# Graph residual norm kernel: the looped program unrolled in groups of 4, 4, 4, 2 and 2 batches, with the gate divided out and the first LayerNorm deferred

## The chip, the cores and the metric

The kernel runs on one core of one Trainium2 chip. The metric is the device time of one execution in microseconds. A profiled execution adds a trace of every instruction. Engines: TensorE (PE, with its weight loads PEld), VectorE (DVE), ScalarE (ACT), GpSimd (POOL) and SyncE (SP), which issues most DMAs.

## What is computed

B = 16 batches, N = 512 nodes, D = 128 features, all in float32. The layer takes eight Euler steps of a graph equation, adds x, normalizes, then mixes a small convolution in, adds and normalizes again. Cut to what matters:

```python
h = einsum('bnd,ed->bne', x, fc_in_w) + fc_in_b
for _ in range(8):                       # dt = 1/8
    ax = einsum('nm,bmd->bnd', adj, h)
    f = sigmoid(alpha)[:, None] * 0.5 * (ax - h) + h @ w_eff - h + x
    h = h + dt * f                       # w_eff = (w * clip(d)) @ w.T
x = layernorm(x + h)                     # over D, eps 1e-5
p = softmax(relu(node_vec1 @ node_vec2), axis=1)
parts = [x]
for a in (adj, adj, p):                  # x times row sums, and once more
    s = sum(a, axis=1)[None, :, None]
    parts += [x * s, x * s * s]
out = layernorm(x + concat(parts, axis=2) @ W + b)
```

## The kernel before

The eight steps are one linear map. With A = gate * adj plus a diagonal (gate = 0.5 dt sigmoid(alpha), per node) and C = dt w_eff, the result is a double sum over powers of A on the node side and matrices R on the feature side. Nine powers of A (0 to 8) are split as i + 3j with i, j in 0..2, so that only A, A^2 and A^3 are needed, as their transposes A1T, A2T and A3T. For a batch the stages are:

- **y1, y2** (function `y`, lines 908 to 919): x times A1T and A2T, 12 matmuls of 512 columns each, into one of two banks `left`. ScalarE copies the high part (L388), VectorE the low part (L685).
- **R** (`inner`, lines 921 to 934), for each of 4 node tiles: x, y1 and y2 (transposed) times the matrices R, 9 matmuls of 384 columns into `right_pair`. They give the parts Z0, Z1 and Z2 for the powers j = 0, 1, 2. ScalarE copies Z2's high part and Z1 (L396, L398), VectorE adds x to Z0 (L693) and makes Z2's low part (L695).

Then come the outer stages, for a group of 4 batches at once, so 512 columns, for each node tile:

- **O1** (`outer`, lines 936 to 949): A3T times Z2, added to Z1 by VectorE (L702) and split into U's high part by ScalarE (L403) and low part by GpSimd (L497). **O2**: A3T times U, added to Z0 by VectorE (L738). That is h + x, and it goes into the first LayerNorm.
- **stat1, norm1, scale1**: VectorE's statistics (L707, L714), ScalarE's square root (L409), five small steps on VectorE for 1/sd and the bias with one Newton step (L721 to L730), and ScalarE's four scalings (L415). **T** (L958): four transposes of the normalized tile into `turn`, split by ScalarE (L427) and VectorE (L752).
- **W** (`mix`, lines 961 to 980), two halves of 2 batches, 12 matmuls each into a pair of banks and a tail: x2 times five weight matrices WP. VectorE adds the bias and the first three with their row sums (L764, L767), ScalarE scales the other two (L439), GpSimd adds them (L515, L519). **stat2, norm2, scale2**: the second LayerNorm, then a store of 4 batches of one node tile by SyncE (L283).

All matmuls of this kind keep float32 precision with three products of high and low parts, in the type fp32r (`three`, L248 to L250):

```python
pe.matmul(bank, weights[0], moving[0], start=first, stop=False)
pe.matmul(bank, weights[0], moving[1], start=False, stop=False)
return pe.matmul(bank, weights[1], moving[0], start=False, stop=last)
```

Small products (powers of C at L789 to L800, `fc` at L819 and L823, the softmax products `soft` at L899, the bias products at L890, all transposes) are plain float32.

Setup: adj comes in as 4 tiles of 256 KB, VectorE scales each by the gate and adds the diagonal (L547, L551), TensorE transposes them (L808), and ScalarE and VectorE split the result into A1T (L335, L557). A2 and A3 are products of A (split into `As`) with A1T and A2T. The gate row vectors for the bias (`vec`, `vback`, `vecT`, `gbias`), the softmax row sums (`soft`, four tiles) and the weights WP follow among the first batches' stages. The bias over nodes, g_bias, is added to Z0 by GpSimd (`base`, L505).

**Order.** The order of the work is written out by hand in three lists of stages, and every engine walks the same lists, taking the stages that it has a part in: FIRST (setup and the inner stages of batches 0 to 3), STEADY (the inner stages of group g beside the outer stages of group g - 1; a loop in hardware, three passes) and LAST (the outer stages of the last group alone):

```python
for stage in FIRST:
    ...
with engine.Fori(1, G) as g:
    for stage in STEADY:
        ...
for stage in LAST:
    ...
```

Each engine runs its instructions in order and waits on semaphores: a matmul stage waits until its bank is drained, so an eviction that is late in VectorE's list holds TensorE. The loop's first stage loads ScalarE's table for the square root (L453). SyncE loads alpha, adj, fc and bias, then x and xT of the first four batches, and then walks a loop of its own (L277 to L283), in which loads wait for buffers and stores for results.

## Time and profile before

| | |
|---|---|
| device time, median of 3 runs | 430.45 us (430.32 to 432.56) |
| span of the profiled execution, first to last instruction | 428.2 us |
| median above the span | 2.25 us |
| instructions | 6512 |
| mean granted clock of TensorE | 0.976 |
| TensorE, VectorE, ScalarE, GpSimd busy | 399.0, 247.9, 188.1, 133.5 us |
| HBM read, written | 10.20, 4.19 MB |

The span is the time from the first to the last instruction of one profiled execution; the execution as a whole takes a little longer, and its own device time is taken as that of the runs, since the profile gives only the span. Busy time is the union of the durations of an engine's instructions. Matmuls are pipelined: a matmul of 512 columns is shown as 0.39 us long, though the next one starts 0.23 us after it, so the distance of two starts tells what one costs. The granted clock is the share of TensorE's full clock of 2.4 GHz that it was given; 0.50 is 1.2 GHz.

### The profile page before, as it was taken

How to read it: one execution, taken by the hardware profiler on the slowest of the kernel's cores; microseconds unless marked ns; L12 is line 12 of the kernel's file. 1: busy time of each engine (PE TensorE's matmuls, PEld its weight loads, DVE VectorE, ACT ScalarE, POOL GpSimd, SP SyncE). 2: the span in 40 equal slices, each digit the busy share in tenths (PEclk: the TensorE clock that was granted, in tenths of full speed). 3: DMA queues.
4: the chain of work that ended last, by engine and by line, in shares of the span. 5: the costliest groups of instructions: out<-in, count | busy, mean ns of one | idle time of the engine just before them, and what ended most of it. 6: DMA issues, size and time to landing. Idle time of an engine off the chain costs nothing.

```text
span 428.2 us, 6512 instructions
## 1 busy us (share of the span) xinstructions
PE 399.0 (93%) x2015; PEld 345.9 (81%) x2015; DVE 247.9 (58%) x846; ACT 188.1 (44%) x494; POOL 133.5 (31%) x140
## 2 busy tenths in 40 slices
PE   4999999999999999997999999979999999999760
PEld 3779887759888898995888999967898999977760
DVE  5775263453235856682276666651557666828994
ACT  1633322244225545446235446462255555435754
POOL 1122202005521432355313253255113322740451
PEclk9999999998999999998999999998999999999986
DMA  6400101001100010223000102220000000010011
GB/s 222 143 2 1 51 0 50 2 2 47 51 0 2 0 53 0 75 73 101 0 0 0 50 0 73 73 90 11 0 0 0 1 24 24 2 51 0 2 50 49
DMA packets 15509, 14.71 MB, mean 34 GB/s; under 512 B 1380, under 2 KB 10852, under 8 KB 15480
## 3 DMA queue, kind: packets, MB, share of 16 engines
q1 hardware_dynamic: 15192, 14.33, 10.7%
q8 instruction: 9, 0.15, 0.1%
q14 instruction: 20, 0.16, 0.1%
q10 hardware_dynamic: 288, 0.07, 0.1%
HBM read 10.20 MB, written 4.19 MB: 34 GB/s over the span
## 4 chain that ended last, share of the span: by engine, by line
PE 83%; DVE 8%; issue 3%; ACT 2%; DMA 2%; POOL 1%; SPq 1%; DVEq 0%; ACTq 0%; POOLq 0%
PE left L248 13%; PE left L249 13%; PE left L250 13%; PE right_pair L248 8%; PE right_pair L249 8%; PE right_pair L250 8%; PE wide L248 3%; PE wide L249 3%; PE wide L250 3%; DVE res L767 2%; DMA x_in<-in_x 2%; PE tail L250 1%; PE tail L249 1%; PE tail L248 1%; PE turn L958 1%
## 5 line engine op out<-in xcount | busy, mean ns | idle before, releaser
L515 POOL TENSOR_TENSOR adapt<-adapt 128x256 f32<-128x256 f32 x28 | 20.8, 742 | 88.6 <-ACT adapt L439 88.3
L693 DVE TENSOR_TENSOR Z<-right_pair,x_in 128x128 f32<-128x128 f32 x64 | 18.6, 290 | 51.2 <-ACT Z L398 51.2
L492 POOL TENSOR_TENSOR y0T_lo<-xt_in,y0T_hi 128x512 fp32r<-128x512 f32 x16 | 21.0, 1310 | 76.7 <-ACT y0T_hi L383 76.7
L396 ACT ACTIVATE Z_hi<-right_pair 128x128 fp32r<-128x128 f32 x64 | 17.4, 272 | 50.9 <-PE right_pair L250 50.9
L485 POOL TENSOR_TENSOR x_lo<-x_in,x_hi 128x512 fp32r<-128x512 f32 x16 | 20.7, 1291 | 56.3 <-ACT x_hi L375 56.3
L409 ACT ACTIVATE sd<-mv,eps_c 128x4 f32<-128x4 f32 x32 | 9.5, 297 | 58.1 <-DVE mv L714 58.1
L248 PE MATMUL left<-Z_hi,A3T_hi 128*128 128x512 f32 x64 | 26.6, 416 | 4.6 <-DVE Z L702 4.6
L439 ACT ACTIVATE adapt<-tail,a 128x256 f32<-128x256 f32 x56 | 23.4, 468 | 13.5 <-PE tail L250 13.5
L702 DVE TENSOR_TENSOR Z<-left,Z 128x512 f32<-128x512 f32 x16 | 10.9, 690 | 31.5 <-PE left L250 25.4
L415 ACT ACTIVATE outb<-res,nb,r 128x128 f32<-128x128 f32 x64 | 26.0, 482 | 5.9 <-DVE nb L730 5.9
L767 DVE SCALAR_TENSOR_TENSOR res<-wide,s,res 128x256 f32<-128x256 f32 x56 | 27.1, 484 | 2.0
L415 ACT ACTIVATE x<-x,nb,r 128x128 f32<-128x128 f32 x64 | 26.3, 486 | 1.7 <-DVE nb L730 1.6
L249 PE MATMUL left<-Z_lo,A3T_hi 128*128 128x512 f32 x64 | 26.7, 417 | 0.0
L250 PE MATMUL left<-Z_hi,A3T_lo 128*128 128x512 f32 x64 | 26.5, 414 | 0.0
L248 PE MATMUL left<-U_hi,A3T_hi 128*128 128x512 f32 x64 | 25.5, 398 | 1.0 <-POOL U_lo L497 0.7
L248 PE MATMUL left<-A1T_hi,x_hi 128*128 128x512 f32 x64 | 25.5, 398 | 0.5 <-POOL x_lo L485 0.5
L497 POOL TENSOR_TENSOR U_lo<-Z,U_hi 128x512 fp32r<-128x512 f32 x16 | 20.5, 1287 | 17.1 <-ACT U_hi L403 17.1
L248 PE MATMUL left<-A2T_hi,x_hi 128*128 128x512 f32 x64 | 25.7, 402 | 0.0
L249 PE MATMUL left<-U_lo,A3T_hi 128*128 128x512 f32 x64 | 25.3, 396 | 0.0
L250 PE MATMUL left<-U_hi,A3T_lo 128*128 128x512 f32 x64 | 25.3, 395 | 0.0
L249 PE MATMUL left<-A2T_lo,x_hi 128*128 128x512 f32 x64 | 25.2, 394 | 0.0
L249 PE MATMUL left<-A1T_lo,x_hi 128*128 128x512 f32 x64 | 25.2, 393 | 0.0
(215 smaller groups left out, 1185.9 us busy)
## 6 DMA issues: line engine op xcount, KB each, us to landing
x_in<-in_x SPq DMA_DIRECT2D x16, 256.0 KB, 2.8
xt_in<-in_xT SPq DMA_DIRECT2D x16, 256.0 KB, 3.3
out<-outb SPq DMA_DIRECT2D x16, 256.0 KB, 2.5
x<-in_adj SPq DMA_DIRECT2D x4, 256.0 KB, 4.1
wp<-in_W SPq DMA_DIRECT2D x1, 192.0 KB, 4.8
wp_more<-in_W SPq DMA_DIRECT2D x1, 128.0 KB, 4.9
wp<-in_W SPq DMA_DIRECT2D x1, 128.0 KB, 6.3
bias_out<-in_bout SPq DMA_DIRECT2D x1, 128.0 KB, 6.1
```

The costliest lines, as they stand in the source:

```text
L248: pe.matmul(bank, weights[0], moving[0], start=first, stop=False)
L249: pe.matmul(bank, weights[0], moving[1], start=False, stop=False)
L250: return pe.matmul(bank, weights[1], moving[0], start=False, stop=last)
L396: nc.scalar.activation(Z2[0][:, t, b * D:(b + 1) * D], bank[:, 2 * D:3 * D], ACT.Copy)
L415: return nc.scalar.activation(dst, src, ACT.Identity, bias=ln["nb"][:, u % 2, b:b + 1], scale=ln["r"][:, u % 2, b:b + 1])
L439: last = nc.scalar.activation(parts[:, m, :, :], tail_v[:, :, m * D:(m + 1) * D], ACT.Copy, scale=factor[:, u:u + 1])
L485: nc.gpsimd.tensor_tensor(xs[1][:, b % 2, :, :].rearrange("p t d -> p (t d)"), x_in[:, b, :], f32(xs[0][:, b % 2, :, :].rearrange("p t d - ...
L492: nc.gpsimd.tensor_tensor(yT[0][1][:, b % 2, :], xt_in[:, b, :], f32(yT[0][0][:, b % 2, :]), ALU.subtract).then_inc(xts_low, 1)
L497: nc.gpsimd.tensor_tensor(U[1][:, t, :], Z1[:, t, :, :].rearrange("p b d -> p (b d)"), f32(U[0][:, t, :]), ALU.subtract).then_inc(u_low, 1)
L515: nc.gpsimd.tensor_tensor(parts[:, 0, :, :], parts[:, 0, :, :], parts[:, 1, :, :], ALU.add).then_inc(adapt_sum, 1)
L693: v.tensor_tensor(Z0[:, t, b, :], bank[:, 0:D], x_in[:, b, t * D:(t + 1) * D], ALU.add).then_inc(inner_base, 1)
L767: v.scalar_tensor_tensor(r, pair[:, :, n * D:(n + 1) * D], factor[:, u:u + 1], r, ALU.mult, ALU.add).then_inc(mixed, 1)
```

## The change

The program is written without a loop, as one list ORDER of stages for 16 batches in groups of 4, 4, 4, 2 and 2. The inner stages of group g stand beside the outer stages of group g - 1, so the last list holds the outer stages of 2 batches (and the last mixing of the group before). In groups of 2, O1 and O2 take 256 columns, there are two transposes and one W half for each node tile.

```diff
-        FIRST = [("splitx", 0), ("AT",), ("C34",), ("A",), ("y1", 0), ("A2", 0), ("Rsum", 1),
...
+    SIZES = (4, 4, 4, 2, 2)
+        ORDER = FIRST + [stage for g in range(1, G) for stage in second(g)] + LAST
...
         def run(engine, stages):
-            for stage in FIRST:
...
-            with engine.Fori(1, G) as g:
...
+            for stage in ORDER:
                 if stage[0] in stages:
-                    stages[stage[0]](0, *stage[1:])
+                    stages[stage[0]](*stage[1:])
```

**The adjacency.** The host gives adj in tile order and also transposed, and alpha spread over 128 rows. With the gate divided out per node, the moving matrix of y1 is the transposed adj plus a diagonal `cog` = (1 - dt)/gate - 1 on it. The four transposed tiles are loaded first, behind alpha and x of batch 0; TensorE's transposes of adj go. A itself is scaled by ScalarE, which sums its rows in the same instruction, and its low part is made by GpSimd. xT is multiplied by 1/gate (`gi_row`) on GpSimd before its split, A3T is scaled by the gate in its eviction. Everything before the first LayerNorm is so carried as h divided by the gate, and eps is scaled per node to fit.

```diff
+                def at_diagonal(t):
+                    dve.wait_ge(adjT_loaded[t], 16)
...
+                    v.scalar_tensor_tensor(AT[:, t, t * P:(t + 1) * P], ident[:, :], cog[:, t:t + 1],
+                                           AT[:, t, t * P:(t + 1) * P], ALU.mult, ALU.add).then_inc(at_ready, 1)
...
+            def split_xT(n):
+                xt = xt_in[:, n % GB, :]
+                pool.wait_ge(xt_loaded[n % GB], 16 * (n // GB) + 16)
...
+                nc.gpsimd.tensor_tensor(xt, xt, gi_row[:, :], ALU.mult).then_inc(xts_scaled, 1)
+                pool.wait_ge(xts_high, n + 1)
...
-            def a_turned(g):
-                for t in range(NT):
-                    pe.wait_ge(a_ready, t + 1)
-                    for mt in range(NT):
-                        turned_a = pe.transpose((left + right)[mt][:, t * P:(t + 1) * P],
...
+            def power2():
                 for kt in range(NT):
+                    pe.wait_ge(a_low, kt + 1)
+                    for mt in range(NT):
...
+                    if kt == 0:
+                        c58()
+                    if kt == 1:
+                        fc()
```

**The first LayerNorm.** The feature matrices are centred (CP[0] is the identity minus 1/D, and w, WP and the bias have their row means taken off), so that h has mean zero and no mean is computed. It isn't scaled: T transposes h as O2's eviction leaves it, the mixing takes it unscaled, and the standard deviation `sd` enters only as a factor of the bias (`bias_c`) in the first mixing step and in the second LayerNorm's eps. Batch-norm instructions are replaced by a square on ScalarE and a sum on VectorE:

```diff
-            def scale1(g, u):
-                act.wait_ge(ln1_norm, NORM * (NT * (g - 1) + u + 1))
-                for b in range(GB):
-                    last = scale(LN[0], b, u, x2[:, u, b, :], x2[:, u, b, :])
...
+            def square1(g, u):
...
+                nc.scalar.activation(sq[:, 0, 0:nb, :], unit(h, g, u), ACT.Square).then_inc(sq1_done, 1)
...
+            def sum1(g, u):
...
+                v.tensor_reduce(ss[0][:, u, 0:nb], sq[:, 0, 0:nb, :], AX.X, ALU.add).then_inc(ss1_step, 1)
...
+            def deviation1(g, u):
...
+                v.reciprocal(inv[0][at], root[0][at]).then_inc(sd1_step, 1)
...
+                v.tensor_tensor(quo[0][at], var[0][at], inv[0][at], ALU.mult).then_inc(sd1_step, 1)
...
+                v.tensor_tensor(sd[0][at], quo[0][at], root[0][at], ALU.add).then_inc(sd1_step, 1)
...
+                if half == 0:
+                    dve.wait_ge(sd1_step, NORM1 * (q + 1))
                 dve.wait_ge(wide_made, at + 1)
-                v.tensor_tensor(r, pair[:, :, 0:D], bias_out[:, :, :], ALU.add).then_inc(mixed, 1)
+                for t in range(2):
+                    b = 2 * half + t
+                    last = v.scalar_tensor_tensor(unit(res, g, u)[:, b, :], bias_c[:, :], sd[0][:, u, b:b + 1],
+                                                  pair[:, t, 0:D], ALU.mult, ALU.add)
```

**Other parts.** x is no longer added to Z0 on VectorE (the identity is part of the matrices); for groups after the first, VectorE adds g_bias there instead, and GpSimd's `base` remains for group 0 alone. The softmax product puts high and low parts of node_vec1 and node_vec2 on 96 rows of one fp32r matmul; the bias product takes one matmul of 96 rows for each node tile instead of three. A2 is made with the four banks together, with the C5 to C8 and fc products between its quarters; the last softmax tiles and WP move into the list of group 1. Loads of x wait for the low part of the split alone.

```diff
-                pe.matmul(tail[:, :], nv1_in[:, t, :], nv2_in[:, :], start=True, stop=True).then_inc(z_made, 1)
+                pe.matmul(tail[:, :], nv_s[0][:, t * P:(t + 1) * P], nv_s[1], start=True, stop=True).then_inc(z_made, 1)
...
                 for t in range(NT):
-                    for j in range(I3):
-                        rows = 2 * NV if j else NV
-                        last = pe.matmul(wide[:, 1, t * D:(t + 1) * D], Vrow[0:rows, j, t * P:(t + 1) * P],
-                                         Qrow[0:rows, j, :], start=j == 0, stop=j == I3 - 1)
+                    last = pe.matmul(wide[:, 1, t * D:(t + 1) * D], Vrow[:, t * P:(t + 1) * P], Qrow[:, :],
+                                     start=True, stop=True)
```

The last list, as the change has it (L is the last group, of 2 batches):

```python
LAST = [("O1", L, 0), ("O1", L, 1), ("ss2", L - 1, 2), ("O1", L, 2), ("O1", L, 3), ("W", L - 1, 3, 0),
        ("nr2", L - 1, 2), ("O2", L, 0), ("sq1", L, 0), ("O2", L, 1), ("T", L, 0), ("ss1", L, 0),
        ("sq2", L - 1, 3), ("sq1", L, 1), ("O2", L, 2), ("sd1", L, 0), ("T", L, 1), ("ss1", L, 1), ("W", L, 0, 0),
        ...
        ("ss2", L, 1), ("sq2", L, 2), ("nr2", L, 1), ("ss2", L, 2), ("sq2", L, 3), ("nr2", L, 2), ("ss2", L, 3),
        ("nr2", L, 3)]
```

## Rows read from the trace of the kernel before

**Rows 1.** The page: busy us (share of the span) and instructions of each engine.

```profile
PE 399.0 (93%) x2015; PEld 345.9 (81%) x2015; DVE 247.9 (58%) x846; ACT 188.1 (44%) x494; POOL 133.5 (31%) x140
```

**Rows 2.** Windows: stretch, its us, engines' busy us (instructions), clock, DMA share, GB/s.

```profile
0.00:12.65 12.65, 6.05 (x22) 4.41 (x22) 6.76 (x18) 4.08 (x9) 2.94 (x10) 1.00 0.75 250
12.65:105.30 92.65, 91.96 (x441) 74.20 (x442) 48.16 (x146) 31.25 (x79) 14.89 (x13) 0.98 0.09 26
105.30:369.50 264.20, 259.64 (x1345) 232.09 (x1345) 152.99 (x528) 123.08 (x333) 95.34 (x95) 0.99 0.09 29
369.50:416.90 47.40, 41.37 (x209) 35.24 (x208) 34.41 (x129) 25.20 (x63) 18.30 (x22) 0.96 0.07 23
416.90:428.20 11.30, 0.02 (x1) 0.00 (x0) 5.56 (x28) 4.51 (x12) 2.05 (x3) 0.70 0.16 49
```

**Rows 3.** Waits of TensorE: who waited for whom, us in total, times, longest.

```profile
PE left L248 <- DVE Z L702: 4.6, 2, 2.3
PE wide L248 <- DVE res L767: 2.8, 1, 2.8
```

**Rows 4.** Timeline at a back edge: start, us, engine, line, [idle before <-releaser].

```profile
197.93 1.29 DVE L702 TENSOR_TENSOR Z<-left,Z 128x512 f32<-128x512 f32 x2 [3.00 <-issue]
198.67 0.50 PE L248 MATMUL left<-Z_hi,A3T_hi 128*128 128x512 f32 x1 [2.31 <-DVE Z L702]
...
200.23 0.63 PE L250 MATMUL left<-Z_hi,A3T_lo 128*128 128x512 f32 x1
```

**Rows 5.** Windows, columns as in rows 2: the stretches after the two back edges.

```profile
199.58:203.00 3.42, 3.42 (x10) 2.64 (x9) 0.00 (x0) 0.39 (x1) 3.19 (x3) 0.50 0.19 56
288.33:291.74 3.41, 3.41 (x9) 2.65 (x9) 0.26 (x1) 1.08 (x3) 3.30 (x3) 0.50 0.32 97
```

**Rows 6.** Timeline of TensorE: 512 columns, a softmax product, the bias products, 256 columns.

```profile
13.22 0.40 PE L250 MATMUL left<-A1T_hi,x_lo 128*128 128x512 f32 x1
13.45 0.39 PE L248 MATMUL left<-A1T_hi,x_hi 128*128 128x512 f32 x1
...
71.47 1.12 PE L899 MATMUL tail<-nv_in 10*128 10x512 f32 x2
72.53 0.40 PE L858 MATMUL wide<-A1T_hi,Vs 128*8 128x512 f32 x1
...
97.64 2.94 PE L890 MATMUL wide<-Qrow,x 4*128 4x128 f32 x24
...
399.74 0.28 PE L248 MATMUL tail<-WP_hi,x2T_hi 128*128 128x256 f32 x1
...
399.85 0.28 PE L249 MATMUL tail<-WP_lo,x2T_hi 128*128 128x256 f32 x1
```

**Rows 7.** The line that loads adj (L287): time to landing of its four DMAs.

```profile
DMA to landing us min/median/max: 3.8/4.1/4.5
```

**Rows 8.** Groups by shape: count, busy us, mean ns of one, idle before.

```profile
L375 ACT ACTIVATE x_hi<-x_in 128x512 fp32r<-128x512 f32 x16 | 10.0, 626 | 2.6 <-DMA x_in<-in_x 2.6
L415 ACT ACTIVATE outb<-res,nb,r 128x128 f32<-128x128 f32 x64 | 26.0, 482 | 5.9 <-DVE nb L730 5.9
L764 DVE TENSOR_TENSOR res<-wide,bias_out 128x256 f32<-128x256 f32 x28 | 11.6, 416 | 4.6 <-PE tail L250 4.1 <-ACT outb L415 0.3
L767 DVE SCALAR_TENSOR_TENSOR res<-wide,s,res 128x256 f32<-128x256 f32 x56 | 27.1, 484 | 2.0
L671 DVE TENSOR_REDUCE zmax<-outb 128x1 f32<-128x512 f32 x4 | 2.7, 686 | 0.1
L492 POOL TENSOR_TENSOR y0T_lo<-xt_in,y0T_hi 128x512 fp32r<-128x512 f32 x16 | 21.0, 1310 | 76.7 <-ACT y0T_hi L383 76.7
```

**Rows 9.** Timeline of GpSimd and VectorE: small steps beside a GpSimd addition.

```profile
186.89 1.30 POOL L505 TENSOR_TENSOR Z<-Z,g_bias 128x512 f32<-128x512 f32 x1
186.99 1.22 DVE L727 SCALAR_TENSOR_TENSOR r<-q,r 128x4 f32<-128x4 f32 x1
188.25 0.16 DVE L730 SCALAR_TENSOR_TENSOR nb<-mv,r 128x4 f32<-128x4 f32 x1
```

More of the change, by code:

```diff
@@ L4, with graph_resnorm_kernel @@
 from math import comb
[L7 removed]
+def graph_resnorm_kernel(nc, x, xT, adjP, adjT, alpha, alphaB, wT, dvec, fcw, bin_, nv1T, nv2, W, bout, out):
     F32 = mybir.dt.float32
@@ new lines, in places, with mix_set @@
+        def places(*names):
+            return {stage: i for i, stage in enumerate(s for s in ORDER if s[0] in names)}
+        left_at = places("y1", "y2", "O1", "O2")
+        y_at = places("y1", "y2")
+        w_at = places("W")
+        free_left = left[left_at[("O2", L, 2)] % 2]
+        MIX_BANKS = [(wide, tail[:, :].rearrange("p (t c) -> p t c", t=2)),
+                     (right_pair, free_left[:, :].rearrange("p (t c) -> p t c", t=2))]
+        def mix_set(g, u):
+            return u % 2 if g == L else 0
@@ L311, in _ @@
+            run({"splitx": next_x, "splitxT": next_xT, "nr2": store})
+            for n in range(B - 2, B):
+                if n + GB < B:
+                    load_x(n + GB)
+            for i in range(NT):
+                sp.wait_ge(stored[i], 16 * G)
         @block.scalar
@@ L976, in mix @@
                 for t in range(2):
-                    weights = [a[:, u % 2, 2 * half + t, :] for a in x2T]
+                    weights = [unit(a, g, u)[:, 2 * half + t, :] for a in hT]
                     three(pe, pair[:, t, 0:PW], weights, [a[:, 0:PW] for a in WC], True, True)
```

1131 lines of the change are left out of this document (658 added, 473 removed), and 29 rows, old and new, of tables (FIRST, LAST, STEADY).

## The prediction

> **What bounds the kernel now.** I read the page first: TensorE is busy for 93% of the span, the next engine for 58% [rows 1]. Then the windows view over the stretches of the program: the start, the rest of the first list, the three passes of the loop, the last list up to the last matmul, and what is left [rows 2]. TensorE is busy for 92.0 of 92.65 us and for 259.6 of 264.2 us in the second and third, but for 6.1 of 12.65 us at the start and 41.4 of the 58.7 us of the last two. So the middle is a stream of matmuls, and VectorE, ScalarE and GpSimd cost nothing there unless they make it wait. The places to gain are the ends, holes in the stream, and TensorE work that is taken out.
>
> Holes: the waits view of TensorE shows 4.6 us in two waits for the first O1 eviction, and 2.8 us in one wait for the mixing [rows 3]. The timeline shows the first kind at a back edge of the loop: VectorE stands for 3.00 us before it starts O1's eviction at 197.93 us, and the profile names "issue", no other engine; TensorE stands for 2.31 us, and the matmul of 200.23 us takes 0.63 us [rows 4]. The granted clock, 1.00 (2.4 GHz) for most of the run, is 0.50 (1.2 GHz) for 3.42 us there and for 3.41 us after the other back edge [rows 5]: after an idle TensorE, both times. Half of each such stretch is lost, 1.7 us.
>
> **The change, part by part.**
>
> *Loop edges.* Unrolling takes away the two back edges: 4.6 us of idle and 2 x 1.7 us at half clock, 8.0 us, and 0.2 us of the matmuls beside them: -8.2 us. The first list, which is straight code, has no hole of that kind in 441 matmuls [rows 2], so I take the cost of longer straight code as nothing; if the gap isn't the edge's, all 8.2 us stay.
>
> *Softmax products.* Now one product in fp32 is two matmuls, from 71.47 to 72.53 us [rows 6]. Four products in fp32r with hi and lo parts stacked over 96 rows become one matmul each of 512 columns, 0.23 us: 4 x (1.06 - 0.23) = -3.3 us. *Bias matmuls:* 24 in 2.94 us [rows 6] become 8 at the same 0.12 us each: -1.9 us. Both lie in the stream, so they count in full.
>
> *Groups of 2.* O1 and O2 of the last two groups take 256 columns where 512 stood. The trace has both: 512 columns start 0.23 us apart, 256 columns 0.11 to 0.12 us apart, weights loaded for each [rows 6]. So twice as many matmuls at half the price: 0 us. The Trainium skill (TensorE: Matmul & The Clock Gate, "Wait — 56ns, not 53.3ns?") gives a fixed 2.5 ns for each warm matmul; by it 96 more would add an estimated 0.2 us, which the rows don't show.
>
> *Start.* The adj transposes go, since adj comes in transposed as well. The gate need not be known before the moving matrix, only cog for the diagonal. But 1 MB more is loaded, and x(0) is first on the queue. In order: adj tiles land 3.8 to 4.5 us after their issue [rows 7], issued half a microsecond apart; the first stretch moves 250 GB/s, so a 256 KB tile takes at most 1.05 us, and x(0), four transposed tiles, x(1) and alpha's rows are in by about 9 us, the four other tiles by about 12 [rows 2, 7]. y1(0) needs x_lo: ScalarE 0.63 and GpSimd 1.29 us after x(0), and tile 0: diagonal 0.35, hi 0.63, lo 0.68 us. That is about 8 us, against 12.65 before, but its four tiles come about 1.2 us apart, so it ends near 12. Then A2 hangs on ScalarE's list: two x parts and four transposed tiles (6 x 0.63), three scalings with their sum read out (3 x 0.91), two hi parts (2 x 0.66), y1's copy and two C copies (1.4) are 9.2 us from x(0)'s landing at 5.3, with about 1.5 us of waits: 16.0 us. C34 follows, and A2 begins at 17.0. Two y1 (2 x 2.75) are done by then, as in a stream that starts at 11.5 us: -1.1 us. Bounds: -4.5 (starts at 8 and never waits) to +3 (the second adj and GpSimd's four lo parts of 1.29 us hold A2 to 21 us).
>
> *Last list.* It takes 47.4 us to the last matmul and 11.3 us behind it, 58.7 us [rows 2]. The 47.4 are 38.3 of matmuls (O1 and O2 96 x 0.233 = 22.4, eight mixes of 12 matmuls at the same rate per column, 1.75 each = 14.0, transposes and changes of kind 1.9) and 9.1 of holes and half clock. With two batches it has 21.0 us of matmuls (11.2 + 7.0 + 1.0, and one mix of the group before, 1.75). The 17.3 us of matmuls that leave it move into the stream in front; they aren't saved. What sets its length is VectorE's list. For a unit of two batches, from rows of the same or half the size [rows 8]: O2's eviction 0.41, square sum 0.41 and var 0.16, sd 3 x 0.17, hT lo 0.41, mixing 2 x 0.28 + 2 x 0.48, second sum and var 0.57, norm 4 x 0.17, and 0.03 between steps: 5.2 us. Four units 20.8, O1's evictions 1.6, and what the group before leaves (a mixing, two sums and norms) 4.2: 26.6 us. Small steps with two SBUF inputs are held while GpSimd runs: one took 1.22 us instead of 0.16, and ended when GpSimd's addition of 186.89 us did [rows 9]; a unit has four such steps for eight now, and I add 1.5 us. It starts 1.4 us in, and after it come 2 x 0.48 on ScalarE, 0.1, and a store of 2.5 us. With 1 us of waits the last list takes 34 us, between 30 (matmuls 21, then a tail of 8 and one wait) and 40 (as ragged as now). The change is 34 - 58.7 + 17.3 = -7.4 us.
>
> *LN1 deferred.* The four scalings of x2 (4 x 0.49 us) leave the way from O2 to the transposes; two squares of 0.63 come in on ScalarE. In the stream that is covered by TensorE's work; were the cover gone it would show as waits for the transposed tiles. In the last list it removes two waits of the transposes, counted above among the holes. What is late next is sd: the mixing on VectorE now waits for it, and the banks of the mix matmuls are free only after that.
>
> *GpSimd.* It takes over scaling xT (16 x 1.3 us) and five lo parts of adj, and gives up 12 bias additions of 1.3 us: some 12 us more on 133.5 [rows 1, 8]. Its wait for the hi part now stands between two of its own operations, and the adds of the mixing queue behind. Cost 0 when covered, bound 14 us (below).
>
> *Rest of the new order.* Lists written anew will have a few waits that the old ones have not; the old stretch 105 to 369.5 shows none but the edges. I take +1.0 us, bounds 0 and 10.
>
> **Sum:** -8.2 - 3.3 - 1.9 + 0 - 1.1 - 7.4 + 1.0 = -20.9 us, a span of 407.3 us from 428.2. The median of the three runs, 430.45, lies 2.25 us above the profiled span, so the time is 409.5 us. About 0.5%, some 2.2 us, can be told from no change.
>
> **Rivals.**
> - *GpSimd as a queue (0.12).* In each of some 14 xT splits in the stream, GpSimd is held for 1.3 + the wait for ScalarE + 1.3 us, and TensorE's next mix waits for the additions behind it. For it: the 1.22 us that VectorE stood behind GpSimd [rows 9]. Against: GpSimd is busy 31% [rows 1]. At 1 us each, +14: 423 us. The Trainium skill (GPSIMD Engine Reference, the table at its head) says that its SBUF interfaces are shared with VectorE and collide with operations of two SBUF inputs; that speaks for more such holds with more GpSimd work, and the step of 186.99 us agrees.
> - *The gap isn't the loop's (0.09).* The DMA or the table load of that moment stops the queues, and it moves with them: 417.5 us. For it: each pass begins with a table load on ScalarE (line 453). Against: VectorE waits for no engine there [rows 4].
> - *Better (0.10).* The start never waits and the last list ends TensorE-bound: -3.4 and -4: 402 us.
> - *Slower (0.05).* LN1's root lies behind each mix: drain, square, sum, var, root, three steps is 0.69 + 0.63 + 0.69 + 0.16 + 0.30 + 0.5, about 3 us and two changes of engine. If the unit's mix matmuls come less than that after its O2, TensorE's next mix waits, in 32 mixes. It decides at 0.66 us each, where the 20.9 us are gone; at 1.0 us each it gives 441 us. Against: the order puts at least another O2 and a transpose between, and R or y stages in the stream.
> - *The forecast as it stands (0.62),* and 0.02 for something else.
>
> **Numbers.** Start -3.4 to +4 and last list -4 to +6 around 409.5, the new waits up to 10, and the first two rivals: 399 to 423 us. Faster 0.93, same 0.02, slower 0.05.
>
> **What would show it.** In the profile after: no "issue" gap on VectorE before an O1, and no half clock in the middle; y1(0) starting near 8 us, A2 near 17; the softmax products as four matmuls and the bias as eight; O1 at 256 columns 0.117 us apart; the last O1 list starting near 373 us and VectorE nearly full behind it; the last matmul about 8 us before the end. It is wrong if waits of TensorE on res, adapt or hT in the stream sum to over 5 us, if a gap of 2 to 3 us is left at no edge, or if A2 starts after 21 us.

## The result, and the profile after it

| | before | after | forecast |
|---|---|---|---|
| time, median of 4 runs, us | 430.38 (428.71 to 432.56) | 423.26 (423.20 to 423.32) | 409.5 |
| profiled span, us | 428.2 | 421.7 | 407.3 |
| A2 begins, us | 15.5 | 19.5 | 17.0 |
| O1 of the last group begins, us | 369.5 | 382.6 | 373 |
| last matmul issued to end, us | 11.3 | 12.8 | 8 |

The changed kernel takes 0.984 of the time before, 95% interval 0.980 to 0.987: a gain clear of the noise but under 2%, a third of what was forecast, and the time lies just outside the range (399 to 423). The page of the changed kernel, in answer to [rows 1]:

```profile
PE 387.3 (92%) x2077; PEld 341.2 (81%) x2077; DVE 239.3 (57%) x692; ACT 176.0 (42%) x493; POOL 147.0 (35%) x163
```

TensorE has lost 11.7 us of busy time, the span only 6.5 us. The windows view, with the columns of [rows 2], cut at A2's start, at the last group's first O1 and behind the last matmul, says where the rest went:

```profile
0.00:19.50 19.50, 8.90 (x33) 6.61 (x33) 10.94 (x25) 9.82 (x20) 8.91 (x24) 1.00 0.90 267
19.50:382.62 363.12, 356.27 (x1883) 313.49 (x1882) 201.72 (x571) 149.51 (x419) 127.22 (x125) 1.00 0.09 27
382.62:408.95 26.33, 22.08 (x165) 21.09 (x164) 18.95 (x69) 11.65 (x38) 8.14 (x12) 1.00 0.06 16
408.95:421.70 12.75, 0.00 (x0) 0.00 (x0) 7.64 (x30) 5.01 (x17) 2.75 (x4) 0.64 0.14 41
```

Against the forecast the 14.4 us that are missing stand in three places: 2.5 us in the start (19.5 for 17.0), 6.8 us in the stream (363.1 for 356.3, and TensorE idle for 6.85 of them), 5.1 us from the last O1 list to the end (39.1 for 34). The waits of TensorE, in answer to [rows 3]:

```profile
PE left L292 <- DVE A1T_lo L654: 10.0, 1, 10.0
PE right_pair L292 <- DVE hT_lo L893: 1.8, 1, 1.8
PE left L292 <- DVE Z_lo L848: 1.6, 2, 1.0
PE left L292 <- DVE Z L856: 1.4, 1, 1.4
PE turn L1123 <- DVE hT_lo L893: 1.3, 1, 1.3
PE wide L1013 <- DVE Vs L746: 1.1, 1, 1.1
PE wide L292 <- issue: 1.1, 1, 1.1
...
PE left L292 <- DVE A2T_lo L698: 0.9, 1, 0.9
PE wide L292 <- ACT adapt L519: 0.8, 1, 0.8
```

The two waits of 2.3 us at the back edges are gone, and no stretch in the middle is at half clock: a window over 13.28 to 412.64 us has a granted clock of 1.00. In their place stand many small waits, each with another releaser, nearly all VectorE's.

The start shows one thing more. The first matmuls of 512 columns, y1(0)'s, start 0.43 us apart up to 13.2 us and 0.23 us apart behind that:

```profile
10.54 0.63 PE L293 MATMUL left<-A1T_lo,x_hi 128*128 128x512 f32 x1
10.97 0.63 PE L294 MATMUL left<-A1T_hi,x_lo 128*128 128x512 f32 x1
...
13.70 0.39 PE L292 MATMUL left<-A1T_hi,x_hi 128*128 128x512 f32 x1
```

That is half clock: in the kernel before, where the granted clock is 0.50, a matmul of 512 columns is shown as 0.63 us long too [rows 4, 5], and the next one starts 0.43 us after it. This trace's first record of the granted clock is at 13.28 us, so the 1.00 that a window ahead of it shows says nothing. In the kernel before, the transposes of adj ran in that time, and y1(0), from 12.65 us on, took 2.9 us for its twelve matmuls; here it took 4.4 us.

### The profile page after: what moved, and what is told of

It reads as the page before. It is cut to its first block, busy times and chain, and to the rows that moved or that the text cites. A ratio compares the mean times of both kernels' runs of the same rounds, so it can differ in the third digit from the quotient of the medians.

```text
span 421.7 us, 6000 instructions
## 1 busy us (share of the span) xinstructions
PE 387.3 (92%) x2077; PEld 341.2 (81%) x2077; DVE 239.3 (57%) x692; ACT 176.0 (42%) x493; POOL 147.0 (35%) x163
## 4 chain that ended last, share of the span: by engine, by line
PE 74%; DVE 15%; ACT 5%; issue 3%; DMA 2%; POOL 1%; SPq 0%; ACTq 0%; DVEq 0%; POOLq 0%
PE left L292 13%; PE left L294 13%; PE left L293 13%; PE right_pair L292 7%; PE right_pair L294 7%; PE right_pair L293 7%; PE wide L292 3%; PE wide L294 3%; PE wide L293 3%; DVE late L915 2%; DVE RF L708 2%; DMA Z<-in_adjT 2%; DVE late L910 1%; PE turn L1123 1%; PE tail L294 1%
## 5 line engine op out<-in xcount | busy, mean ns | idle before, releaser
L292 PE MATMUL left<-A1T_hi,x_hi 128*128 128x512 f32 x64 | 26.6, 416 | 10.0 <-DVE A1T_lo L654 10.0
L915 DVE SCALAR_TENSOR_TENSOR late<-wide,s,late 128x256 f32<-128x256 f32 x60 | 29.0, 484 | 2.1
L292 PE MATMUL left<-Z_hi,A3T_hi 128*128 128x512 f32 (+1 forms) x80 | 28.1, 352 | 1.6 <-DVE Z_lo L848 1.6
L292 PE MATMUL left<-U_hi,A3T_hi 128*128 128x512 f32 (+1 forms) x80 | 28.2, 353 | 0.0
L294 PE MATMUL left<-Z_hi,A3T_lo 128*128 128x512 f32 (+1 forms) x80 | 28.0, 350 | 0.0
L293 PE MATMUL left<-Z_lo,A3T_hi 128*128 128x512 f32 (+1 forms) x80 | 28.0, 350 | 0.0
L293 PE MATMUL left<-U_lo,A3T_hi 128*128 128x512 f32 (+1 forms) x80 | 28.0, 349 | 0.0
L294 PE MATMUL left<-U_hi,A3T_lo 128*128 128x512 f32 (+1 forms) x80 | 28.0, 349 | 0.0
L625 POOL TENSOR_TENSOR late<-late,adapt 128x256 f32<-128x256 f32 x32 | 23.5, 735 | 9.8 <-DVE late L915 8.5
L294 PE MATMUL left<-A1T_hi,x_lo 128*128 128x512 f32 x64 | 25.8, 402 | 0.0
L294 PE MATMUL left<-A2T_hi,x_lo 128*128 128x512 f32 x64 | 25.3, 395 | 0.0
```

The source lines that it names most:

```text
L625: nc.gpsimd.tensor_tensor(r, r, parts[:, 0, :, :], ALU.add).then_inc(res_full, 1)
L915: v.scalar_tensor_tensor(r, pair[:, :, n * D:(n + 1) * D], factor[:, u:u + 1], r, ALU.mult, ALU.add).then_inc(mixed, 1)
```

## Experiments

"Left out" marks the kernels without the correction of ScalarE's root; all others compute what the changed kernel does. Medians, against the kernel before on the same chip (429.9 to 430.8 us there).

| kernel | time, us | ratio to before, 95% interval | span, us |
|---|---|---|---|
| changed kernel | 423.26 | 0.984 (0.980 to 0.987) | 421.7 |
| before, loop written out | 422.54 | 0.9815 (0.976 to 0.987) | 420.5 |
| the same, correction left out | 417.93 | 0.972 (0.969 to 0.976) | 415.1 |
| groups of 4, 4, 4, 4 | 423.78 | 0.985 (0.980 to 0.990) | 421.9 |
| low part of tile 1 on VectorE | 422.95 | 0.983 (0.978 to 0.988) | 421.4 |
| gate's row loaded later | 421.78 | 0.980 (0.978 to 0.983) | 420.3 |
| three steps moved | 418.95 | 0.975 (0.971 to 0.979) | 417.4 |
| first norm's correction left out | 421.24 | 0.981 (0.977 to 0.985) | 419.5 |
| both corrections left out | 415.62 | 0.966 (0.961 to 0.971) | 414.0 |
| last mix on VectorE | 423.96 | 0.985 (0.983 to 0.987) | 422.4 |
| norm behind the mix | 423.33 | 0.984 (0.982 to 0.986) | 421.7 |
| sums of squares on ScalarE | 419.75 | 0.977 (0.973 to 0.981) | 418.3 |
| all repairs, sums on ScalarE | 413.87 | 0.964 (0.961 to 0.967) | 412.2 |

**1. The loop alone.** The kernel before, its loop written out, nothing else:

```diff
-            with engine.Fori(1, G) as g:
+            for g in range(1, G):
...
-            with sp.Fori(2, G) as g:
+            for g in range(2, G):
```

> The kernel before, with its loop over the groups written out in all engines' programs, and nothing else. Forecast's step (the loop edges are worth 8.2 us, half clock included): span about 420, no idle stretch of TensorE of 2 to 3 us at 198 and 287 us, no half clock behind them, ratio about 0.981. Rival (the gap isn't the loop's: VectorE's chain there is late for another reason and the wait stays under another name): span 426 to 429, ratio 0.995 to 1.0. If the first holds, the whole other part of the change is worth about 1 us in sum here.

It gave 422.54 us, with an interval that holds the changed kernel's ratio. The windows of this kernel, from its A2 on:

```profile
17.41:361.85 344.44, 343.52 (x1775) 300.19 (x1773) 198.62 (x669) 148.80 (x403) 110.20 (x107) 1.00 0.09 27
361.85:409.50 47.65, 41.36 (x209) 35.12 (x208) 34.70 (x131) 25.31 (x63) 18.56 (x22) 0.96 0.07 23
409.50:420.50 11.00, 0.00 (x0) 0.00 (x0) 5.30 (x27) 4.50 (x12) 1.80 (x3) 0.73 0.16 48
```

From A2 to the last O1 list it takes 344.4 us where the looped kernel takes 369.5 - 15.5 = 354.0. TensorE is idle for 0.9 us of them, in the looped kernel for 5.2. So the gap was the loop's, and longer straight code costs nothing here. Two of the three loads of ScalarE's table for the root (L453, 1.28 us each), those at the back edges, went too. The third is at 106.0 us, as the looped kernel enters its first pass, and no gap of TensorE stands beside it, which speaks against the loads as the cause. The 9.5 us are the 4.3 us less of idle time and three stretches at half clock, 1.7 us each: the two of the forecast, and a third, which the looped kernel had before its first pass:

```profile
100.60:104.02 3.42, 3.42 (x11) 3.42 (x12) 1.08 (x3) 0.67 (x5) 3.27 (x3) 0.50 0.00 0
```

That row is of the kernel before, right behind its 24 bias products. The written-out kernel has the same products at 99.5 us, and its clock stays at 1.00 there; why was not tried, and that this stretch is the loop's isn't shown. The mean granted clock differs from run to run of the looped kernel, from 0.971 to 0.989 in all but one. Its four runs at 0.984 to 0.989 have spans of 425.1 to 426.6 us, those of the written-out kernel, at 0.985 to 0.989, 419.4 to 421.3: at nearly equal clock, 4 to 7 us are the edges'. In the profiled execution the start was 1.9 us longer (the four adj tiles took 4.7 us to land at the median, 4.1 in [rows 7], and y1(0) took 3.5 us for 2.9), which is why the span shows 7.7 and the stream 9.5.

What follows for the question: **the loop is worth the whole gain of the change, and the rest of it, forecast at -12.7 us, came to nothing.** The next runs ask where that went.

**2. The groups.** Four groups of 4; in the last list both halves of each mix are there, one half in each set of banks.

> The changed kernel with groups of 4, 4, 4, 4 in place of 4, 4, 4, 2, 2; in the last list both halves of a mix are there and alternate between the two sets of banks. Theory 1 (the groups of 2 save in the last list and give back some 4 us in waits between 320 and 390 us): the waits of TensorE in that stretch go, the last O1 list starts near 362 and the last list takes about 52 to 56 us, so the span is 425 to 429 beside 421.7 now. Rival (what was given back in the stream was as much as what the last list gained): span 420 to 423.

0.2 us of span between the two, 0.5 us in the medians (423.68 to 424.00 against 423.20 to 423.32): the rival, to the size of what can be told. The last list of this kernel lasts 46.8 us to the end of the last matmul and 14.0 behind it, 60.9, no shorter than the 58.7 of before. So the groups of 2 do shorten the last list, by 21.8 us, but the stream is 21.7 us longer with them: 18.5 of matmuls and 3.1 of waits. One caution: the last list was written anew for this run, and in it TensorE waits 3.5 us for ScalarE's copy `adapt` and then has 3.4 us at a granted clock of 0.50. Without these (3.5 us, and half of 3.4) it would last an estimated 55.7 us, inside the 52 to 56 of theory 1. The run compares two written lists, not the size of the groups alone.

**3. The start.** The low part of tile 1 made on VectorE:

```diff
-                if t != 1:
-                    dve.wait_ge(at_high, t + 1)
+                dve.wait_ge(at_high, t + 1)
```

> The changed kernel with the low part of transposed adj tile 1 made on VectorE in place of GpSimd. Theory 1 (VectorE's operations with two inputs in SBUF are held while a GpSimd operation of 1.28 us runs beside them): the diagonal step that took 1.65 us and its neighbour fall to about 0.2 to 0.7 us, A2 begins at 18.5 to 19 in place of 19.5, time 0.5 to 1 us less. Rival (the start is set by when the transposed tiles and adjP land): A2 within 0.2 us of 19.5, time the same.

A2 began at 19.5 again and 0.3 us came off the time, as the rival had it, but not for its reason. The two diagonal steps fell from 1.65 us together to 0.35 each, as theory 1 said, and VectorE's `wTs`, for which TensorE had waited 0.62 us at 15.18, was ready 0.5 us sooner. In this execution, though, all twelve matmuls of y1(0) started 0.43 us apart, 5.1 us for 4.4, and so took up that half microsecond. With y1(0) as before A2 would begin near 19.0, an estimate from these rows. Then the row alone:

```diff
-                    (gi_row[:, :], alphaB, row_loaded)):
...
+            sp.dma_start(gi_row[:, :], alphaB).then_inc(row_loaded, 16)
```

> The changed kernel with the load of the gate's row (128 x 512, 256 KB, needed first for xT) moved from ScalarE's queue to the sync queue behind the loads of the adjacency, and nothing else. Theory 1 (it shares the DMA engines with the first transposed adjacency tile, which landed at 7.87 us, and at 6.22 in the combination where the row was moved): the first tile lands near 6.2, y1(0) starts at 8.2 to 8.5, A2 at 17.8 to 18.2 in place of 19.5, time 1.2 to 1.7 us less. Rival (the low part on VectorE, which went with it in the combination, was needed for it): A2 at 18.8 or later, time under 0.7 us less.

A2 began at 17.98 and 1.5 us came off the time, as theory 1 had it. The issues of the changed kernel in its first 9 us (size, median us to landing), and then those of this one:

```profile
Z<-in_adjT SPq DMA_DIRECT2D x4, 256.0 KB, 6.8
...
x_in<-in_x SPq DMA_DIRECT2D x2, 256.0 KB, 5.5
...
gi_row<-in_alphaB ACTq DMA_DIRECT2D x1, 256.0 KB, 6.5
```

```profile
Z<-in_adjT SPq DMA_DIRECT2D x4, 256.0 KB, 4.9
...
x_in<-in_x SPq DMA_DIRECT2D x2, 256.0 KB, 4.3
...
gi_row<-in_alphaB SPq DMA_DIRECT2D x1, 256.0 KB, 6.3
```

A row that is needed only for xT, behind y2(0), was in transfer on the second queue beside x(0) and the first transposed tile. Out of the way, the tiles land 1.9 us sooner and y1(0) begins at 7.89 for 9.98. The edit changes the queue and the place in the order at once, so which of the two counts isn't shown.

**4. The stream.** Three steps of the order moved:

```diff
-                 ("RC",), ("splitxT", 0), ("A2",), ("A2e", 0), ("A2e", 1), ("A2e", 2), ("A2e", 3), ("RClo",),
+                 ("RC",), ("A2",), ("A2e", 0), ("A2e", 1), ("A2e", 2), ("A2e", 3), ("RClo",), ("splitxT", 0),
...
-("vec", 0), ("y2", 3), ("splitx", 5), ("vback", 0)
+("vec", 0), ("y2", 3), ("vback", 0)
...
-                ("y2", n), *ahead(n), ("O2", p, 0), ("O2", p, 1),
+                ("y2", n), *ahead(n), ("O2", p, 0), *late_setup(g, 3), ("O2", p, 1),
```

(ScalarE makes R_hi in its RClo stage, ("splitx", 5) stands behind ("vec", 2), and the centering of WP is part of the last step of late_setup.)

> The changed kernel with three steps of its written-out order moved, nothing left out: ScalarE copies the four blocks of A^2 ahead of R_hi and y0T_hi; the split of x(5) (and with it GpSimd's scaling of xT(4)) stands behind the third vector product; the centering of the output weights and the last softmax steps stand behind O2 of the first unit in place of ahead of y2(4). Theory 1 (these three are what the waits of 1.08, 1.25 and 1.59 us at 36.77, 83.83 and 117.62 us come from, and the stream is bound by TensorE else): all three go, the last O1 list starts 3 to 4 us earlier (near 379), span near 418. Rival (VectorE's list is the bound of that stretch and another wait takes their place): the last O1 list starts under 1.5 us earlier, span 420 to 421.

All three waits are gone from this kernel's list of waits, the last O1 list begins at 378.3, and the span is 417.4: theory 1, somewhat more than it said. They came from the order of the lists (ScalarE's at 36.77 us, GpSimd's and VectorE's at the other two), not from their load, since no step was left out. Two of them in the timeline of the changed kernel (start, us, engine, line), first the vector products, then y2(4):

```profile
81.23 1.29 POOL L589 TENSOR_TENSOR x_lo<-x_in,x_hi 128x512 fp32r<-128x512 f32 x1 [6.31 <-ACT x_hi L459]
81.28 0.15 DVE L781 COPY V<-turn 128x4 f32<-128x4 f32 x1
81.46 1.09 DVE L744 CAST Vs<-V 128x16 fp32r<-128x16 f32 x1
82.48 1.26 POOL L598 TENSOR_TENSOR xt_in<-xt_in,gi_row 128x512 f32<-128x512 f32 x1
82.59 1.19 DVE L746 TENSOR_TENSOR Vs<-V,Vs 128x16 fp32r<-128x16 f32 x1
...
83.83 0.40 PE L1013 MATMUL wide<-A3T_hi,Vs 128*8 128x512 f32 x1 [1.09 <-DVE Vs L746]
...
115.34 0.83 DVE L819 TENSOR_TENSOR wp<-wp,wmean 128x640 f32<-128x640 f32 x1
...
116.79 0.68 DVE L856 TENSOR_TENSOR Z<-left,Z 128x512 f32<-128x512 f32 x1
...
117.62 0.47 PE L292 MATMUL left<-A2T_hi,x_hi 128*128 128x512 f32 x1 [1.43 <-DVE Z L856]
```

At 81 us two steps of 16 elements a partition last 1.09 and 1.19 us and end as GpSimd's two operations do, while the same two take 0.18 us each at 88.6 and 88.8; the copy ahead of them, which reads PSUM, takes 0.15 beside the first. At 115 us the eviction that frees y2's bank stands behind the centering of the output weights. The Trainium skill (SBUF — State Buffer, "Who interferes with whom") counts casts and copies, where their operands meet the conditions of a mode with two ports, among VectorE's operations that can contend with GpSimd for the port pair which the two share, beside those with two SBUF inputs; the cast at 81.46, with one input, agrees.

The other waits, in the groups of 2, were tried at one place, the second norm of unit 0 put behind the mix of unit 1's second half:

> The changed kernel with one stage moved in the first list of the groups of 2: the second norm of unit 0 behind the mix of unit 1's second half. Theory 1 (the wait of 0.95 us at 328.9 is the four small steps and the four scalings of 1.28 us that stand ahead of the mix on VectorE and ScalarE): that wait goes, span 0.8 to 1 us less. Rival (the norm is then late for the mix of unit 2, whose buffer it frees): the wait moves behind 333 us, span within 0.3 us.

The rival: 423.33 us. The wait of 0.8 us on adapt went, one of 0.7 us on late (the mix of unit 2) came, and the longest wait on Z_lo grew from 1.0 to 1.2 us. Here, what was put later was late for the next.

**5. The last list.** First the small steps of both norms left out:

```diff
-                v.reciprocal(inv[0][at], root[0][at]).then_inc(sd1_step, 1)
...
-                v.tensor_tensor(sd[0][at], quo[0][at], root[0][at], ALU.add).then_inc(sd1_step, 1)
+                v.tensor_scalar(sd[0][at], root[0][at], 2.0, None, ALU.mult).then_inc(sd1_step, 1)
```

> The changed kernel with the correction of ScalarE's root left out in both norms (two of three steps of VectorE for the deviation, three of four for the scale of the second norm); ScalarE's root is taken as it is. Theory 1 (VectorE's list with its small steps sets the last list, and delays in the groups of 2): the tail behind the last matmul falls from 12.8 to about 9 to 10 us, waits for hT_lo and Z_lo behind 380 us halve, span 415 to 418. Rival (the last list is set by the chain through the mixes and ScalarE's scalings): the tail falls by under 1.5 us, span 419.5 to 421.

> The changed kernel with the correction of ScalarE's root left out in the first norm alone (the deviation that the bias is scaled by; two of three steps of VectorE), kept in the second. Leaving it out in both took 7.7 us off the span. Theory 1 (of the last list's excess the waits for hT_lo come from the first norm's steps and the long tail from the second's): 2 to 4 us less than the changed kernel, span 418 to 419.5, the tail behind the last matmul still over 11.5 us. Rival (all small steps count alike, by their number: 2 of 5): 3 us less, but off the tail as much as off the waits. If under 1 us goes, it is the second norm alone.

Both left out: -7.7 us of span, of which 2.2 before the last O1 list, 2.9 in it and 2.6 in the tail, more than theory 1 said. In the first norm alone: -2.2 us of span, -2.0 us of time. The tail stayed above 12 us (12.4), and TensorE's waits for hT_lo fell from 1.8 and 1.3 to 1.5 and 0.6 us. So the first norm's steps make the transposes and mixes wait. The other 5.5 us, more than two thirds, came off with the second norm's steps on top, a part of it ahead of the tail; those alone were not tried.

Is that the change's own? The written-out kernel of experiment 1 with the like steps left out:

> The kernel before with its loop written out and the correction of ScalarE's root left out in both norms (three of five small steps of each norm). It tells whether the changed kernel's dependence on these steps is its own. Theory 1 (only the changed kernel, with its list shorter and two of its groups half as wide, is bound there by VectorE's steps; before, TensorE's 256-column work covered them): 2 to 3.5 us less than the written-out loop alone (span 417 to 418.5), most of it in the tail. Rival (the norms set the end before as well): 6 us or more less (span 414.5 or under), as in the changed kernel.

-5.4 us of span, -4.6 us of time, 4.1 of the 5.4 behind the last O1 list: between the two forecasts, nearer to the rival. So the norms were on the way to the end before, too.

The chain that ended last, in order of time, for two stretches of the changed kernel's end (start, us, what):

```profile
405.19 0.48 DVE late L915
405.67 0.08 DVE inv L884
405.78 0.58 DVE quo L886
406.38 0.16 DVE sd L888
406.54 0.34 DVE hT_lo L893
406.88 0.34 DVE ss L875
...
415.89 0.20 ACT root L533
416.11 0.18 DVE inv L930
416.31 0.17 DVE quo L932
416.51 0.17 DVE sd L935
416.70 0.18 DVE r L937
416.90 0.53 ACT late L543 x2
...
417.50 0.20 ACT root L533
```

Here is what the forecast missed. hT_lo of the last unit, for which TensorE waits 1.8 us, stands in VectorE's list behind the mixing and the deviation of the units before. And at the end three norms (units 1 to 3) run one behind the other, each with a root on ScalarE that VectorE waits for. VectorE's own waits from the first O1 of that list to the end sum to 7.5 us:

```profile
DVE Z L856 <- PE left L294: 2.5, 3, 1.0
DVE hT_lo L893 <- ACT hT_hi L510: 1.5, 3, 0.6
DVE late L910 <- PE tail L294: 1.4, 1, 1.4
DVE inv L930 <- ACT root L533: 1.2, 4, 0.3
DVE Z L845 <- ACT Z L482: 0.6, 1, 0.6
...
```

Is it VectorE's work or the row of hops from engine to engine? One hop through GpSimd (two additions of 0.72 us) taken away, at the price of two VectorE operations:

```diff
+                if g == L and u == 3:
...
+                    v.tensor_tensor(r, r, parts[:, 0, :, :], ALU.add).then_inc(mixed, 1)
...
+                    v.tensor_tensor(r, r, parts[:, 1, :, :], ALU.add).then_inc(res_full, 1)
```

> The changed kernel with the two additions of the last unit's output mix made on VectorE in place of GpSimd (0.72 us each there), nothing else. Theory 1 (behind the last matmul the row through GpSimd, 1.45 us behind VectorE's own last step at 413.4, is on the path): res of the last unit is full near 414.1 in place of 414.84, the tail is 0.6 to 1 us shorter. Rival (VectorE's in-order list sets the end: it has the norms of units 1 and 2 to make there until 416.8 anyway, and two operations more make it longer): the tail is the same or up to 0.7 us longer.

+0.7 us of span and of time (423.70 to 424.05 against 423.20 to 423.32): the rival. Then the other way, work given from VectorE to ScalarE:

```diff
+                if nb == 2:
+                    for b in range(2):
+                        last = nc.scalar.activation(sq[:, 0, b, :], unit(h, g, u)[:, b, :], ACT.Square,
+                                                    accum_out=ss[0][:, u, b:b + 1])
...
-                v.tensor_reduce(ss[0][:, u, 0:nb], sq[:, 0, 0:nb, :], AX.X, ALU.add).then_inc(ss1_step, 1)
```

(the same for the second norm; groups of 4 keep the reduction)

> The changed kernel with the sums of squares of the groups of 2 made by ScalarE itself (one square per batch that also sums it, two where there was one) in place of VectorE's reduction of 0.34 to 0.41 us per unit and norm; the whole computation is kept. Theory 1 (VectorE's in-order list sets the end of the last list; a hop through GpSimd taken off it at the price of two VectorE operations cost 0.7 us): eight reductions of the last group leave its list, the waits for hT_lo get shorter and the tail too, 1.5 to 3 us less (span 418.7 to 420.2), though ScalarE gets some 0.3 us per unit and norm. Rival (any engine's work on the row of hops counts alike): ScalarE's second square takes the place of the reduction, under 0.7 us less.

3.5 us less (419.72 to 419.83), more than theory 1 said, with nothing left out. This kernel's last list, to compare with the last two windows above:

```profile
382.47:407.10 24.63, 22.10 (x165) 21.11 (x164) 16.61 (x59) 13.59 (x59) 7.43 (x11) 1.00 0.06 17
407.10:418.30 11.20, 0.07 (x1) 0.00 (x0) 5.63 (x26) 5.84 (x26) 2.84 (x4) 0.68 0.16 48
```

VectorE went from 26.6 to 22.2 us of work, ScalarE from 16.7 to 19.4, and the list from 39.1 to 35.8: of 4.4 us taken off VectorE 3.3 came back in time. VectorE's waits in that list grew from 7.5 to 8.8 us, 0.6 each for the roots and for hT_hi: that is what the 2.8 us more on ScalarE cost.

**6. Together.** Order, start (both edits) and both corrections left out; the same with four groups of 4:

> The changed kernel with everything that was found put together: the three moved steps, both corrections of the root left out, the low part of transposed tile 1 on VectorE, and the load of the gate's row moved off ScalarE's queue behind the loads of the adjacency. If the effects add (3.5 for the order, 7.7 for the norms, 0.3 for the low part, 0.5 for the load): span 409 to 411, time about 411.5. If order and norms overlap (the same slack of VectorE bought twice): span 412 to 413.

> As the combination, but with groups of 4, 4, 4, 4. With the corrections in place the sizes differed by 0.2 us of span (421.9 against 421.7). Theory 1 (the groups of 2 pay their VectorE steps per group, so they gain most once these are fewer): groups of 4 are 2 to 4 us slower than the combination with 2, 2. Rival (sizes don't matter here): within 1 us.

410.04 us (ratio 0.954, 0.951 to 0.957; span 408.7), so they add up, to within 1 us; and 412.51 us (0.960, 0.957 to 0.963). With fewer steps per norm the kernel with groups of 2 is 2.5 us faster, with all steps 0.5: theory 1. Each group pays the same small steps for half the batches. Here too the last list of the groups of 4 has a wait for `adapt` (2.6 us) and 3.4 us at half clock behind it, so size and order aren't told apart. Two more on top of the first, one with the second norm of the last two units made together, one with the last mix on VectorE and unit 0's norm moved:

> The fastest combination so far (span 408.7, corrections of the root left out) with the second norm of the last two units made together. Theory 1 (the end is a row of steps of single units, one behind the other): 0.7 to 1.2 us less, span 407.5 to 408. Rival (the two units don't wait for each other once the corrections are gone, and the pair waits for the later one): no gain or up to 0.5 us lost.

> The fastest combination so far (span 408.7, corrections of the root left out, single norms at the end) with the last mix's additions on VectorE and the second norm of unit 0 moved behind the mix. VectorE's steps per norm are one here, not four. If its list no longer sets the end: 0.6 to 1 us less from the mix and 0.7 from the moved norm, span 407.0 to 407.5. If VectorE is still the bound of the end: 408.0 to 408.5.

410.55 and 409.88 us, ranges that overlap with 410.04 (409.72 to 410.49): neither can be told from it. The pair was tried on the whole computation too, and then replaced by the two last edits:

> All of the computation kept, corrections too: the changed kernel with the three moved steps, the gate's row loaded behind the adjacency, the low part on VectorE, and the second norm of the last two units made together (one root and four small steps for both, VectorE scaling one unit and ScalarE the other). If the effects add (4.3 for the order, 1.6 for the start, 1 to 1.5 for the pair): span 414.3 to 415, time near 416. If the pair only moves the wait, 415.5 to 416 of span.

> All of the computation kept: the changed kernel with the three moved steps, the row loaded behind the adjacency, the low part on VectorE, single norms at the end (not the pair), the last mix's additions on VectorE and the norm of unit 0 behind the mix. Sum of what the parts gave or should give: 421.7 less 4.3, 1.5, 0.3 and 1: span near 414.7. With the pair of norms the like combination had 415.7, its tail as long as the changed kernel's; if the pair was worth nothing or less, this one is 0.7 to 1.2 us faster than it; if the pair was worth 1 us and the tail is set by VectorE's list, this one is no faster.

417.75 and 418.26 us, with spans of 415.7 and 416.6. The start gave 2.0 and the stream 4.2 us, but the tail behind the last matmul kept its 13 us in both. Why fewer small steps for a pair didn't help isn't shown; the pair has to wait for its later unit, and the list ahead of it is as long. Last, the order, the start, and the sums on ScalarE:

> All of the computation kept: the changed kernel with the three moved steps, the row loaded behind the adjacency, the low part on VectorE, and the sums of squares of the groups of 2 on ScalarE; no pair of norms, no last mix on VectorE. 421.7 less 4.3, 1.5, 0.3 and whatever the sums give: span 412.6 to 414.1, against 415.7 for the best combination so far that keeps the whole computation. By the rival 415 to 415.6.

413.87 us (413.55 to 414.86), span 412.2, ratio 0.964 (0.961 to 0.967), just under the forecast 412.6: the fastest here that leaves nothing out, 2.2% under the changed kernel. Its stream and last list:

```profile
17.38:376.28 358.90, 355.49 (x1883) 313.77 (x1882) 198.47 (x567) 151.14 (x437) 128.54 (x125) 1.00 0.09 29
376.28:400.95 24.67, 22.13 (x165) 21.10 (x164) 16.65 (x59) 13.58 (x59) 7.46 (x11) 1.00 0.06 17
400.95:412.21 11.26, 0.04 (x1) 0.00 (x0) 5.59 (x26) 5.84 (x26) 2.80 (x4) 0.72 0.15 47
```

## Why the prediction was right and wrong

**Loop edges, -8.2: right,** and shown alone (430.78 to 422.54 us on one chip). The rival "the gap isn't the loop's" is out. The idle part holds at nearly equal clock too; the number of half-clock stretches differs from run to run, and the third one may be chance.

**Softmax and bias products, -5.2: about right.** The four softmax products are single matmuls and the eight bias products take 1.05 us together for 2.94 [rows 6]. Counted from start to start in the whole stream, the softmax products fell from 4.1 us in the written-out loop to 1.05, and the bias products from 2.9 to 0.8: 5.1 us. The stream of the kernel with four groups of 4 alone would not show it: it is 3.0 us shorter than the written-out loop's (341.5 for 344.4) with 2.8 us more of idle time, but it has also lost the twelve matmuls of y1(1), some 2.8 us, which now stand ahead of A2.

**Groups of 2, 0: 1.5 us too little.** Two matmuls of 256 columns in a row start 0.117 us apart, as forecast. But the 192 of the last two groups took 23.9 us, start to start, where 96 of 512 take 22.4, the slower first ones behind each pause counted in. The matmuls of the last list came to 22.1 us for a forecast 21.0.

**Start, -1.1: wrong by 2.5 us, within its bounds.** The failed step is the landing of the tiles, counted in one row at "at most 1.05 us" a tile: a 256 KB row on the second queue went beside the first tile. So y1(0), forecast at about 8 us, began at 9.98, and at 7.89 with the row moved. The row's place is worth 1.5 us by itself; with the low part on VectorE as well, A2 began at 16.9 to 17.9 in the combinations. Two terms beside it were off as well. A y1 was priced at 2.75 us, and y1(0) took 4.4 us, most of it at half clock. And A2 was hung on ScalarE's list, while TensorE stood for `wTs` at 15.18, which is late in VectorE's list; from there to A2 are 4.3 us of its own work.

**New waits, +1.0: too small by 5 us, within its bounds of 0 to 10.** The failed step is "a few waits that the old ones have not", priced at 1.0 us because the old stretch shows none. TensorE is idle for 6.85 us of the stream, for 0.9 in the written-out loop. The changed kernel has three waits of 0.9 to 1.4 us in the part with groups of 4 and four of 0.5 to 1.1 us in the groups of 2. Moving three steps took 3.4 us of idle time and 4.2 us of the stream away. The other 2 us of the 6.8 that the stream is over are longer matmul time, 0.8 of it O1 and O2 at 256 columns; the rest was not taken apart. The forecast read from the sums of busy time that the other engines "cost nothing there unless they make it wait", and didn't ask of the new lists what stands ahead of each eviction.

**Last list, -7.4: wrong by 5.1 us, inside 30 to 40.** The step that failed is not VectorE's work, forecast at 28.1 us with contention and measured at 26.6 (18.95 + 7.64). It is "1 us of waits", with 1.4 us ahead of the first step: VectorE waits 7.5 us, 5.1 more than these 2.4, and needs 36 us from the first O1 to its last step. It waits for TensorE in O1 and once in a mix, and for ScalarE's copy of hT and root in nearly every unit, while all its steps stay in one order. That the norms' small steps are the term to cut (7.7 us for both), that a VectorE operation more costs its length (last mix) and that one less gives most of it back (sums on ScalarE) is shown; how much of the 7.5 us another order would save is not.

**The rivals.** "GpSimd as a queue" named 423 us, the time that came, but not by its mechanism: no wait of TensorE ends on GpSimd's additions. It had a part: two held steps at 81 us and those of the start. "LN1's root behind each mix" did not occur in the stream; in the last list the first norm's steps do stand behind each mix, and are part of its 2.2 us. "GpSimd: 0" held otherwise, with 147.0 us of work for a forecast 145.

**The range** reached to 423.0 and missed by 0.3 us. The three places stayed within their bounds, but all came out on the bad side, and two of them, the stream and the last list, hang mostly on the same thing, the order of VectorE's list. None of the forecast's three signs of being wrong came: TensorE waited 0.8 us for adapt in the stream and not at all for hT, no gap of 2 to 3 us was left, and A2 began at 19.5. The stream's loss was spread over seven waits of 0.5 to 1.4 us, each with another releaser.

## What to carry to other kernels

Before costing a large rewrite, make its cheapest part alone: writing out the loop gave the whole gain here. A list of 27 us of work on an in-order engine that exchanges results with others in every unit lasted 36 us here; cost such a list by walking the chain of a unit, not by its sum. Two ways to shorten it were seen. Taking operations off the engine that carries it paid (sums read out by ScalarE's own square). Moving a step back within it paid where the next user of that step was far off (the centering of the output weights), and only moved the wait where it was near (the second norm in the groups of 2). And when the work that TensorE did first is taken away, as the transposes of adj were, the products behind it may run at half clock in its place, as y1(0) did.

## What was not expected of the hardware

- With the loop written out, the mean granted clock from 17 to 362 us was 1.00, where it fell to 0.50 three times before; one of these falls, at 100.60 us, came right behind the 24 bias products, with no idle time of TensorE ahead of it.
- The first matmuls of y1(0) started 0.43 us apart, for 3.2 us in one execution and for 5.1 us in the next (low part on VectorE), before they fell to 0.23 us.
- A cast of 128 x 16 elements with one SBUF input took 1.09 us beside a GpSimd operation of 1.29 us; a copy from PSUM just ahead of it took 0.15 us.
- One load of 256 KB on a second queue, issued with the first tile, made four tiles land 1.9 us later at the median (6.8 against 4.9 us), where 256 KB at the 267 GB/s of the first window would be 1.0 us, an estimate.
